# Cross-attention with half-height matmuls: two key heads side by side in the array's rows

### What does this kernel compute?

```python
H, KV, HD = 16, 4, 96                 # 16 query heads, 4 key heads of 96
hidden = concatenate([context, latents], axis=1)         # (4, 1601 + 256, 512)
q = (latents @ Wq.T).reshape(b, 256, H, HD)
k = (hidden @ Wk.T).reshape(b, s_len, KV, HD)
v = (hidden @ Wv.T).reshape(b, s_len, KV, HD)
scores = einsum('bkgqd,bksd->bkgqs', q, k) / sqrt(HD)    # g: 4 query heads for each key head
attn = softmax(scores, axis=-1)
out = einsum('bkgqs,bksd->bkgqd', attn, v)
return out.reshape(b, q_len, H * HD) @ Wo.T
```

### Which lines change?

The 8 groups become 4 passes of 15 steps; a pass holds two key heads with two of the four query heads of each. In the array's rows head `s` of the pair uses rows 64`s` to 64`s`+63. A head's 96 dimensions are split in 64 and 32: the first 64 take three matmuls (high by high, high by low, low by high); for the other 32 one matmul has high and low key parts in its 64 rows against the high query part twice, and one of 33 rows has the high key part against the low query part with the shift row. That makes 5 matmuls for each head and key tile, 10 in a step of one key tile. The values go as matmuls of 64 keys: the upper and the lower half of a key tile accumulate into sums of their own (4 banks), which ACT and DVE copy out and GpSimd adds. The scores have one tile of two banks in place of two such tiles. A coarse unit of the passes 1 to 3 is 4 half-height matmuls over one block of 512 keys (16 units in a pass); pass 0 uses full-height matmuls on key and query parts that DMAs gather. The query split moves from ACT to GpSimd.

```diff
-EDGE = -(-KV2 * S2 // P)
+EDGE = -(-KV2 // 2 * S2 // P)
...
-GROUPS = 2 * KV2
-PAIRS = (NT2 + 1) // 2
-STEPS = GROUPS * PAIRS
+SIDE = P // 2
+REST = HD2 - SIDE
+KX, KL, KD, KE = range(4)
+QH, QL, QD, QS = range(4)
+TERMS = ((KX, QH, SIDE), (KX, QL, SIDE), (KL, QH, SIDE), (KD, QD, SIDE), (KE, QS, REST + 1))
+PASSES = KV2
+STEPS = PASSES * NT2
+OUTS = 2 * PASSES
+BLOCKS = [(i * BANK, min(BANK, S2 - i * BANK)) for i in range(4)]
+UNITS2 = 4 * len(BLOCKS)
...
-        ps_s = [st.enter_context(nc.psum_tensor(f"b_s{i}", [P, 2 * BANK], F32)) for i in range(2)]
+        ps_s = st.enter_context(nc.psum_tensor("b_s", [P, 2 * BANK], F32))
         ps_m = st.enter_context(nc.psum_tensor("b_m", [P, 2 * BANK], F32))
-        ps_o = st.enter_context(nc.psum_tensor("b_o_ps", [P, BANK], F32))
-        ps_x = st.enter_context(nc.psum_tensor("b_x", [P, BANK], F32))
+        ps_o = st.enter_context(nc.psum_tensor("b_o_ps", [P, 4 * BANK], F32))
...
+            def coarse(p, i, b):
...
+                if p == 0:
...
+                    for s in range(2):
+                        mm = pe.matmul(out[:, s * BANK:s * BANK + n], q_first[:, s, at], k_first[:, s, c0:c0 + n],
+                                       start=True, stop=True)
+                else:
...
+                    for kc, qc in ((KX, QH), (KD, QD)):
+                        for s in range(2):
+                            mm = pe.matmul(out[:, s * BANK:s * BANK + n], q[side(s), p % 2, qc, at],
+                                           kx[side(s), pair, kc, c0:c0 + n], start=kc == KX, stop=kc == KD)
...
             def scores(k, b):
...
-                pe.wait_ge(exp_done.sem, exp_done.at(b, k - 1))
-                for i, t in keys_of(k):
-                    t0, rows = KT2[t]
-                    for s, (a, m) in enumerate(PARTS):
-                        mm = pe.matmul(ps_s[k % 2][0:rows, i * BANK:(i + 1) * BANK], kt[:, kv, a, t0:t0 + rows],
-                                       q[:, kv % 2, m, hp * BANK:(hp + 1) * BANK], start=s == 0, stop=s == 2)
+                pe.wait_ge(exp_done.sem, exp_done.at(b, k))
+                for i, (kc, qc, deep) in enumerate(TERMS):
+                    for s in range(2):
+                        at = slice(s * SIDE, s * SIDE + deep)
+                        mm = pe.matmul(ps_s[0:rows, s * BANK:(s + 1) * BANK], kx[at, p // 2, kc, t0:t0 + rows],
+                                       q[at, p % 2, qc, :], start=i == 0, stop=i == len(TERMS) - 1)
                 mm.then_inc(s_made.sem, 1)
 
             def values(k, b):
...
-                for i, t in keys_of(k):
-                    rows = KT2[t][1]
-                    for s, (a, m) in enumerate(PARTS):
-                        mm = pe.matmul(ps_o[0:HD2 + 1, :], v[0:rows, slot(g // 2), a, t, :],
-                                       pr[0:rows, k % 2, m, i * BANK:(i + 1) * BANK],
-                                       start=t == 0 and s == 0, stop=t == NT2 - 1 and s == 2)
-                mm.then_inc(pv_done.sem, 1)
+                for s in range(2):
...
+                    for i, (a, m) in enumerate(PARTS):
+                        for r in range(2):
+                            mm = pe.matmul(sum_of(s, r), v[side(r), slot(2 * (p // 2) + s), a, t, :],
+                                           pr[side(r), k % 2, m, s * BANK:(s + 1) * BANK],
+                                           start=t == 0 and i == 0, stop=t == NT2 - 1 and i == 2)
+                    mm.then_inc(pv_done.sem, 1)
```

More of the change, by code:

```diff
@@ L844, in projections @@
     return s + [("v", last, t) for t in TILES_OF_CHUNK[last]]
-FRONT = 5
 def projection_steps(ahead):
     last = len(CHUNKS) - 1
[L853 to L856, removed]
+    behind = {("k", 2, 0): [0], ("k", 2, 2): [1], ("v", 2, 4): [2], ("v", 2, 5): [3],
[3 rows of a table added]
@@ L857, in projection_steps @@
     s = []
-    for k, p in enumerate(proj):
-        if p in before:
-            s += [("max", 0, before[p])]
+    for k, x in enumerate(projections()):
         s += [("proj", k)]
[L862 to L867, removed]
+        s += [("max", 0, i) for i in behind.get(x, [])]
+        if x[0] == "k" and x[2] == 0 and x[1] < last and not (ahead and x[1] == 0):
+            s += [("hidden", x[1] + 1)]
+        if x == ("k", 0, 2) and not ahead:
+            s += [("queries", 0)]
+        if x == ("k", 1, 2):
+            s += [("queries", 1)]
@@ L868, in projection_steps @@
     return s + [("row", 0)]
[L871 to L875, removed]
 def attention_steps(last):
     s = []
-    pieces = pieces_by_group()
+    twice = (3, 6, 9, 12)
+    wo, y = [("wo2", k) for k in range(FT)], [("y2", k) for k in range(FT)]
     for k in range(STEPS):
[L883 to L887, removed]
-        s += step if j else step[::-1]
[L889 to L904, removed]
@@ new lines, in attention_steps @@
+        p, j = divmod(k, NT2)
+        units = []
+        if p + 1 < PASSES and 1 <= j <= 12:
+            first = j - 1 + sum(x < j for x in twice)
+            units = [("max", p + 1, i) for i in range(first, first + 1 + (j in twice))]
+        step = [("scores", k)] + units[:-1] + [("pv", k - 2)] * (k >= 2) + units[-1:]
+        s += step if j else step[::-1]
+        if j == 0 and p in (1, 2):
+            s += [("queries", p + 1)]
+        if p + 1 < PASSES and j == 13:
+            s += [("row", p + 1)]
@@ new lines, in attention_steps @@
+        if p and j in (4, 7):
+            s += [("sums", 2 * (p - 1) + j // 7)]
+        if p and j in (5, 8):
+            s += [("spread", 2 * (p - 1) + j // 8)]
+        if p == 3 and j == 2:
+            s += [("queries", 0, "next")]
+        if p in (1, 2) and j == 8:
+            s += [("hidden", p - 1, "spare", "next")]
+        if last and p == 2 and j >= 3:
+            s += [wo.pop(0)]
+        if last and p == 3 and j >= 3:
+            s += [y.pop(0)]
+        if last and (p, j) == (3, 2):
@@ L979, in cross_attention @@
[L979 to L991, removed]
+        k_first = over(pf_mem, "b_k_first", [HD2, 2, S2], F32R)
@@ L992, in cross_attention @@
+        assert v_mem + 4 * 2 * FT * T <= wo_mem
         y_c = (y_in0, y_in1)
         y_later = y_first
-        ws_mem = -(-(kt_mem + 3 * 4 * 2 * S2) // 64) * 64
+        x2t = [over(pr_mem + 4 * 2 * D * i, f"c_x2t{i}", [P, 2, D], F32R) for i in range(2)]
+        x2 = over(pr_mem + 4 * 4 * D, "c_x2", [P, 3, D])
+        x2_bits = over(pr_mem + 4 * 4 * D, "c_x2_bits", [P, 3, D], F32R)
+        ws_mem = -(-(kx_mem + k_pair) // 64) * 64
         ws = over(ws_mem, "c_ws", [P, 2, C, D], F32R)
@@ L1026, in cross_attention @@
[L1026 to L1034, removed]
+        first_q_in, first_k_in = sem("b_first_q_in", 64), [sem(f"b_first_k_in{i}", 64) for i in range(len(BLOCKS))]
+        ends_in = sem("b_ends_in", 64)
@@ L1036, in cross_attention @@
+        columns, recips, recs_made, spread = (sem(f"b_{k}", OUTS) for k in ("columns", "recips", "recs_made", "spread"))
+        y_made = sem("b_y_made", OUTS, 2)
         names = ("lw_in bias_in lb_done w_full w_sum w_hi w_lo wo_hi wo_lo y_in y_hi y_lo y_full turned t_hi t_lo "
@@ L1064, in bank_of, with side, rest, sum_of @@
         def bank_of(k):
-            s = ps_s[(k % 4) // 2]
-            return s[:, (k % 2) * BANK:(k % 2 + 1) * BANK]
-        def key_parts(i, bank, c0, n):
-            own, share = kt[0:HD2, i, :, c0:c0 + n], kt[i * 32:(i + 1) * 32, KV2 - 1, :, c0:c0 + n]
-            return (((own[:, HI], own[:, LO]), bank[0:HD2, 0:n]), ((share[:, HI], share[:, LO]), bank[HD2:P, 0:n]))
-        def keys_of(k):
-            j = k % PAIRS
-            return [(i, 2 * j + i) for i in range(2) if 2 * j + i < NT2]
-        def shape_of(k):
-            tiles = keys_of(k)
-            return KT2[tiles[-1][1]][1], BANK * len(tiles)
+            tile = (ps_s, ps_o)[k % 4 // 2]
+            return tile[:, (k % 2) * BANK:(k % 2 + 1) * BANK]
+        def side(s):
+            return slice(s * SIDE, (s + 1) * SIDE)
+        def rest(h):
+            return slice((h % 2) * SIDE, (h % 2) * SIDE + REST), slice((h % 2) * SIDE + REST, (h % 2 + 1) * SIDE)
+        def sum_of(s, r):
+            return ps_o[0:HD2 + 1, (2 * s + r) * BANK:(2 * s + r + 1) * BANK]
+        def maxima_in(p, i):
+            return ps_o[:, 2 * BANK:4 * BANK] if p == 0 and i % 2 else ps_m
         def run(e, handle):
@@ L1133, in load_chunk, with load_queries, first_queries, first_keys @@
                         sp.dma_start(f(hid[:, j % 2, :, c, own:n]), xt_dram[:, :, c, b * T:(b + 1) * T]).then_inc(text_in[c].sem, 16)
-            def load_queries(b, kv):
-                at = kv * G2 * HD2
-                sp.dma_start(qraw[:].rearrange("d (h t) -> d h t", h=G2),
-                             q_dram[at:at + G2 * HD2, b * T:(b + 1) * T].rearrange("(h d) t -> d h t", h=G2))\
-                  .then_inc(q_in.sem, 16)
+            def load_queries(b, p):
+                pair, hp = divmod(p, 2)
+                for s in range(2):
```

(126 more changed lines are left out.)

361 lines of the change are left out of this document (194 added, 167 removed), and 3 rows, old and new, of the table behind.

### What does the profiler show before the change?

One profiled execution on the slowest core, in us unless ns is written; L12 is line 12 of the kernel. 1 busy time (PEld: TensorE's weight loads), 2 busy tenths in 40 slices (PEclk: granted clock), 3 DMA queues, 4 the chain that ended last, 5 costly groups with the idle time before them and its releaser, 6 DMA issues.

```text
span 1878.8 us, 28064 instructions
## 1 busy us (share of the span) xinstructions
PE 1844.8 (98%) x9384; PEld 1517.1 (81%) x9384; DVE 1240.5 (66%) x2239; ACT 1168.8 (62%) x2056; POOL 707.7 (38%) x720
## 2 busy tenths in 40 slices
PE   7999999999999999999999999999999999999998
PEld 5888888888888788977779877789777798777776
DVE  5766666666666712578865688755788746788555
ACT  5766657666566633477775577774676764777621
POOL 5666757777576522202203012112012130123431
PEclk8999999999999999999999999999999999999999
DMA  4101101001010244200101100012001114000220
GB/s 175 29 29 29 46 11 55 28 28 45 11 56 13 108 183 143 67 5 17 29 20 50 43 9 19 23 33 79 5 5 28 29 51 163 11 18 14 87 89 29
DMA packets 59585, 89.85 MB, mean 48 GB/s; under 512 B 7254, under 2 KB 42454, under 8 KB 58720
## 3 DMA queue, kind: packets, MB, share of 16 engines
q1 hardware_dynamic: 59488, 88.57, 14.9%
HBM read 67.52 MB, written 21.03 MB: 47 GB/s over the span
## 4 chain that ended last, share of the span: by engine, by line
PE 56%; DVE 3%; ACT 1%; issue 1%; DMA 0%; SPq 0%; ACTq 0%; POOLq 0%
PE b_o_ps L1286 16%; PE b_s L1273 16%; PE b_s L1228 7%; PE b_s L1224 6%; PE b_m L1244 5%; PE b_m L1309 4%; DVE b_pr L1109 2%; PE b_s L1330 1%; DVE b_mx L1497 1%; ACT b_pf L1409 0%; DMA a_hid<-x_t 0%; ACT b_pr L1103 0%; PE b_x L1255 0%; PE b_s L1343 0%; PE b_m L1330 0%
## 5 line engine op out<-in xcount | busy, mean ns | idle before, releaser
L1286 PE MATMUL b_o_ps<-b_pr,b_v 128*97 128x512 f32 (+1 forms) x1440 | 376.1, 394 | 4.0 <-DVE b_pr L1109 3.0
L1273 PE MATMUL b_s<-b_q,b_kt 97*128 97x512 f32 (+1 forms) x1440 | 375.1, 394 | 0.0
L1109 DVE TENSOR_TENSOR b_pr<-b_pf,b_pr 128x1024 fp32r<-128x1024 f32 (+1 forms) x256 | 318.2, 1243 | 68.3 <-ACT b_pr L1103 68.2
L1497 DVE TENSOR_REDUCE b_mx<-b_m 128x1 f32<-128x1024 f32 (+1 forms) x256 | 286.6, 1119 | 110.3 <-PE b_m L1244 109.9
L1409 ACT ACTIVATE b_pf<-b_s 128x1024 f32<-128x1024 f32 (+1 forms) x256 | 248.0, 969 | 121.7 <-PE b_s L1273 121.7
L1286 PEld LDWEIGHTS b_o_ps<-b_pr,b_v 128*97 128x97 f32 (+1 forms) x1440 | 230.9, 162 | 104.6 <-issue 14.5
L1273 PEld LDWEIGHTS b_s<-b_q,b_kt 97*128 97x128 f32 (+1 forms) x1440 | 262.1, 185 | 62.3 <-issue 0.8
L1103 ACT ACTIVATE b_pr<-b_pf 128x1024 fp32r<-128x1024 f32 (+1 forms) x256 | 257.6, 1006 | 46.9 <-PE b_o_ps L1286 43.2
L1622 POOL TENSOR_TENSOR b_y<-b_recs,b_o 96x512 f32<-96x512 f32 x32 | 41.5, 1295 | 639.3 <-ACT b_recs L1436 639.3
L451 PE MATMUL a_ring<-a_xt,w_a 128*128 128x512 f32 x1128 | 278.5, 398 | 0.0
L451 PEld LDWEIGHTS a_ring<-a_xt,w_a 128*128 128x128 f32 x1128 | 208.6, 190 | 41.1
(11 more groups left out here) (129 smaller groups left out, 2651.0 us busy)
## 6 DMA issues: line engine op xcount, KB each, us to landing
hraw<-in_ctx_t SPq DMA_DIRECT2D x92, 128.0 KB, 2.4
raw_a<-in_w_qkv SPq DMA_DIRECT2D x30, 384.0 KB, 3.2
raw_a<-in_w_o SPq DMA_DIRECT2D x32, 256.0 KB, 3.0
queries<-a_q SPq DMA_DIRECT2D x24, 256.0 KB, 2.0
b_qraw<-queries SPq DMA_DIRECT2D x16, 384.0 KB, 3.8
attended<-b_y SPq DMA_DIRECT2D x32, 192.0 KB, 2.1
y_first<-attended SPq DMA_DIRECT2D x4, 1536.0 KB, 7.4
x_t<-a_xt SPq DMA_DIRECT2D x2, 2048.0 KB, 7.7
```

The lines of the kernel that those rows point to most:

```text
L1109: dve.tensor_tensor(pr[0:rows, k % 2, LO, 0:n], pf[0:rows, k % 2, 0:n], f(pr[0:rows, k % 2, HI, 0:n]), ALU.subtract).then_inc(p_lo.sem, 1)
L1273: mm = pe.matmul(ps_s[k % 2][0:rows, i * BANK:(i + 1) * BANK], kt[:, kv, a, t0:t0 + rows], q[:, kv % 2, m, hp * BANK:(hp + 1) * BANK], sta ...
L1286: mm = pe.matmul(ps_o[0:HD2 + 1, :], v[0:rows, slot(g // 2), a, t, :], pr[0:rows, k % 2, m, i * BANK:(i + 1) * BANK], start=t == 0 and s = ...
L1497: dve.reduce_max(mx[:, g % 2, t, half:half + 1], ps_m[:, 0:MAXW[half][1]], X).then_inc(mx_made.sem, 1)
```

### How fast was the old version?

| | before |
|---|---|
| PE busy | 1844.8 us (98%), 9384 matmuls |
| PEld busy (weight loads) | 1517.1 us (81%) |
| DVE busy | 1240.5 us (66%) |
| ACT busy | 1168.8 us (62%) |
| POOL busy (GpSimd) | 707.7 us (38%) |
| granted PE clock, mean | 0.995 |

### What happened to the run time?

Slower: a run takes 6.1% more time than it did.

The changed kernel takes 1993.02 us (median of 4 runs, 1991.78 to 1996.11), the kernel before 1879.43 us: a ratio of 1.0607, 95% interval 1.0591 to 1.0622. It is slower by 113.6 us, where 1830 us were forecast. The profiled execution's span is 1994.3 us.

A forecast was written before the change was run, and what follows sets the result against it. The prediction took TensorE to bound the cross-attention; 1879 us, less 63 saved on scores, plus 8 for stretched pairs and 6 for new waits, gave 1830 us, range 1808 to 1895 us.

The forecast's parts named there:

- two halves of the rows running at the same time: Cross-attention on TensorE: if two matmuls in different row halves run together, a pair costs one full-height spacing, 261 ns.
- the bound of 252 ns: Half-height pairs: two weight loads need at most 252 ns, from 256-column matmuls 126 ns apart, and fit under 261 ns.
- The 8 us that were allowed for stretching pairs: Half-height pairs in the cross-attention: 8 us added because two weight loads fit only tightly under one spacing.
- The rival of 2090 us: Loads into the halves don't overlap: pairs take 376 ns in scores, 324 ns in values; near 2090 us; slower had 0.26.
- The saving of 63 us: Scores matmuls: 1200 spacings where there were 1440, so 240 x 261 ns = 63 us less.
- the 3.7 us within which the other engines' work was said to fit: Attention step: the other engines' work, with VectorE's subtract of 1243 ns and maximum of 1119 ns, fits in about 3.7 us.
- the term of about 6 us for new waits: About 6 us added for scores waiting for the exponential, first maxima for gathering DMAs, doubled coarse units for the maximum.
- The single scores tile: Scores steps: one tile makes every step wait for the exponential of the step before, within about 6 us of waits.
- The coarse units stay at 512 spacings: Coarse units on TensorE: their matmul time was taken as unchanged by the change, at 512 spacings.

### Why was the prediction wrong?

1830 us were forecast, within 1808 to 1895, and 1993.02 were measured, 113.6 more than before the change. The main cause of the measured outcome: the change saved TensorE's time and then left TensorE waiting. Its busy time is the same in both kernels (1844.8 and 1844.7 us), its idle time went from 34.0 to 149.6 us. Three causes were taken away one at a time: maxima over half of each block of keys, which leave the other half out, gave 44.5 us; pass 0's coarse units straight from the keys, without the gathering DMAs, 23.7 us; scores ahead of values at the start of a pass 16.5 us; and all three together 84.9 of the 113.6 us. (A coarse unit is the few matmuls whose result VectorE reduces to the maxima of the scores; outside pass 0 they all go through one tile.)

- The forecast rested on two halves of the rows running at the same time, so that a pair costs one full-height matmul. That was right: 2880 half-height values matmuls were busy for 376.4 us, 1440 full-height ones for 376.1. The Trainium skill says so in "TensorEngine Tiling (Array Packing)", Key Properties: tiles "can execute LdWeights and Matmul in parallel". By that rule, the trace agrees.
- That two weight loads fit under one pair was right, but not by the bound of 252 ns that was worked out from matmuls of 256 columns: pairs came 232 ns apart, and ten loads with a mean of 182 ns began and ended within 1.11 us, so they ran into each other. The 8 us that were allowed for stretching pairs weren't needed: ten half-height scores matmuls took 1.16 us. The rival of 2090 us, loads that don't overlap, didn't happen, so the kernel is slower for another reason than the one named.
- The saving of 63 us (240 spacings of 261 ns) was a little too large. Busy time divided by count (261 ns) holds the fill at each change of group; the spacing inside a group is 232 ns, so 240 spacings are 56 us. The scores' busy time fell by 50.8 us. For the same reason a step before the change lasts 3.16 us and not the 3.7 us within which the other engines' work was said to fit, so there was less room than was thought.
- The step that failed is the term of about 6 us for new waits. It named the right ones (the single scores tile makes scores wait for the exponential, the first maxima wait for gathering DMAs, the doubled coarse units wait for the maximum behind the subtract) and put 6 us on them without any working. In the trace they hold 24.3 us (exponential), 26.6 us (gather) and 42.5 us (maxima), 93.4 us together, and beside them values wait 14.5 us for the low part, which was not named.
- The maxima's wait could have been worked out from the durations before: a coarse unit may start only when the maximum of the one before has been read out of the same tile, and that took 1.12 us on average, behind a subtract of 1.24. Before, one unit stood in each step of 3.16 us. After, four of the fifteen steps of each of the first three passes hold two units. A unit that stands behind scores of 1.16 us waits for a maximum that takes 1.23 us and begins about 0.2 us into them; one that stands behind values of 1.39 us waits for a maximum that begins only after the subtract. Such a step took 4.32 us at 512 keys a unit; 3.01 us and one more unit of 0.46 make 3.47, and 3.47 us is what it took with the maxima halved. Whether a second tile for the coarse units would do as well stays open, since VectorE's own work in such a step, about 3.7 us, is longer than 3.47.
- The single scores tile was said to make every step wait. Only 28 of 240 steps did, most of them at the start of a pass. Putting scores ahead of values at the start of a pass took 16.5 us off the kernel, but little of it from this wait (24.3 to 20.8 us) and most from the values' wait for the low part (14.5 to 1.1 us).
- "The coarse units stay at 512 spacings" was right in number and wrong in place. A pass covers two key heads, so the units that must be done before a batch's first scores doubled, from 8 to 16, and they stand in the head (the projections ahead of a batch's first scores), where the half-height matmuls save nothing. Without the gather the second batch's head was still 83.3 us against 70.5, and TensorE was busy in 80.5 us of it.
- The gather cost more than its wait. After TensorE had stood for 4.4 us the granted clock was 0.58 and 0.56 in the next 4 us (between the levels of 2.4 and 1.2 GHz, mostly the lower), and twelve projection matmuls took 2.70 us in place of 1.60. The Trainium skill's page "TensorE: Matmul & The Clock Gate", Part 1, tells that idleness halves the clock and activity restores it; by that rule, the trace agrees, also in the tail, where a wait of 5.0 us was followed by a clock of 0.50. Without the gather the mean clock of the run rose from 0.982 to 0.994, but the half-height units that took its place between full-height projections took 0.66 us each in place of 0.46, so that the run got only 23.7 us back.
- Halving the height of the values saves nothing by itself and takes two more banks, the ones of the second scores tile. It still paid here: with full-height values and two scores tiles the waits for the exponential were gone, but each switch between half and full height cost up to 0.2 us (a step 3.41 us in place of 3.01), and the kernel took 2006.45 us. The Trainium skill's page "TensorEngine Tiling (Array Packing)", Key Properties, says that a change of mode drains the engine; the trace agrees, at up to 0.2 us.

What stays open: with the three causes away, the kernel takes 1908.16 us, 28.6 more than before, though the second batch's attention alone is 7.8 us shorter. By stage the heads are 49.1 us longer in all and the tail 8.4 us, the attentions 26.1 us shorter. By TensorE's time 42.8 us of idle time are left, 20.1 of them for the exponential, 15.8 for maxima and 5.0 for VectorE in the tail. No run took these away or isolated the heads and the tail.

### What carries over to other kernels?

When TensorE is at 98% and a change shortens one of its stages, walk through the new order and ask for each shared tile whether what lies between two uses is still longer than the reader's time, and count in that time what the reader does first. Price each new wait by the durations of the rows and its count, not as a round sum: here waits of at most 2.1 us (60 times, maxima), 1.1 us (28 times, exponential) and 5.7 us (nine times, gather) outweighed a saving of 51 us. And look at where a group's preparation lands when groups get larger: work that hid behind the group before may move to the start, where nothing hides it.

### What did the runs show of the hardware?

- Pairs of half-height matmuls with a weight load each ran at the full-height spacing of 232 ns for 512 columns, without a trace of stretching; twelve took 1.39 us, and six full-height ones took 1.38 us.
- A switch between half-height and full-height matmuls cost up to 0.2 us each way (3.41 against 3.01 us for a step with two; 0.24 us a step as the mean of a batch's attention). At a switch the next weight load began together with its matmul, and 0.23 us ahead of it without a switch.
- A wait cost TensorE more than its listed idle time: with the maxima halved the waits for them fell by 25.7 us, and the busy time fell by 22.7 us as well.
- After a wait of 4.4 us the granted clock fell to between its two levels, near the lower, for about 4 us. The waits of at most 1.2 us in the second batch's attention left it at 1.00, but in the last batch's attention two waits of 1.12 and 1.76 us, with 2.1 us of matmuls between them, were followed by 0.57 over 4 us, and ten half-height scores matmuls lasted 2.35 us there in place of 1.32.
